# Attention heads handled by fours, with two added matrix products ahead of each batch of transposes

## The chip, the cores and the metric

The program runs on the 8 cores of one Trainium2 chip. Each core computes one of 8 sequences, 512 tokens of width 128, and no core talks to another. The time is the device time of the slowest core, in microseconds.

## What is computed

Four blocks follow one another, each added to the stream: a two-layer Mamba block, a mixture-of-experts FFN, causal attention with 16 heads of width 8 and an ALiBi bias, and the same FFN once more. The change lies in the attention:

```python
k = k.reshape(b, s, H, D)            # q, v alike; H = 16, D = 8
attn = jnp.einsum('bqhd,bkhd->bhqk', q, k) * (1.0 / jnp.sqrt(jnp.float32(D)))
bias = slopes[:, None, None] * jnp.tril(rel)
bias = jnp.where(j > i, NEG_INF, bias)
attn = jax.nn.softmax(attn + bias[None], axis=-1)
y = jnp.einsum('bhqk,bkhd->bqhd', attn, v).reshape(b, s, e)
return y @ W_proj + b_proj
```

## The kernel before

Everything stays in on-chip memory after the loads. A core works on two chunks of 256 tokens (CH = 2, C = 256), that is four blocks of 128 query tokens, numbered 0 to 3. Heads go in 4 groups of 4; within a group, head g lies on partitions 32g to 32g + 31, where q and k stand as a few low and high parts of their 8 numbers.

A score is one head of one query block: the product of 128 queries with all keys up to their own block, so 128, 256, 384 or 512 columns. There are 32 scores to a chunk (AT) and 64 in all. `place(a)` gives the order: in a chunk group by group, in a group first the four heads of the lower query block, then the four of the upper one. Four scores of the same block and group are a quad; there are 16. The first chunk's quads have 128 and 256 columns in turn, the second's 384 and 512.

Score a goes through five steps on three engines:

- `pe_score` (TensorE, line 1022): a product with 32 rows, into bank a mod 3 of SCORE. It waits until the maximum of score a - 3 has been taken.
- `dve_max` (VectorE, line 1033): adds the bias, writes the negated sum to `probs` (4 buffers) and leaves its minimum in `neg_max`. Buffer a mod 4 is free when score a - 4 has been transposed.
- `act_exp` (ScalarE, line 1039): the exponential in place. Its sum goes to `row_sum`, which takes a second instruction, ACTIVATION_READ_ACCUMULATOR.
- `pe_tr` (TensorE, line 1050): one transpose for each 128 keys, into one of two TR banks.
- `evac`: the copy from the bank to `probs_T`, by ScalarE (line 1072) for even a and by VectorE (line 1074) for odd a.

When a quad is complete, `pe_pv` (line 1090) multiplies it with V: each product has 128 rows and 32 columns of the array, four heads beside one another, and a head has 8 columns of V and 24 of zeros. The result lies in a YA bank as features by tokens. The softmax's sums lie the other way, tokens on partitions. So for each group `dve_inverse` takes their reciprocals and spreads each over 32 columns, `pe_rx` (line 1109) transposes them, `act_rr` (line 1115) copies them out of the scratch bank, and `dve_yn` (line 1121) multiplies. After the four groups of a chunk, `pe_ao` (line 1129) projects: 8 products of 128 columns in full fp32, which the trace shows as 16 instructions. `dve_att_add` adds the result to the stream.

The order on each engine is written out by hand. `attention_pe` runs over the 64 scores; in round a it issues score a + 2, the transposes of a - 1 and, where a mod 4 is 3, the product with V of the quad before. Behind each round the table PLACES names further steps: the last projections of q, k and v (`pe_qk`, `pe_v`, lines 965 to 967 and 994 to 996), the layer norms (`dve_att_norm`, `dve_ffn_norm`), the routing of the next FFN, and the steps of the output. ("a", c) is the loop over the scores of chunk c, ("f", t) that over the 11 pieces of FFN tile t. VectorE's and ScalarE's loops are built the same way. Engines meet by semaphores alone.

The FFN and the q and k projections use products of 128 rows, 128 columns and 256 moving columns on numbers that are split into a high and a low part, three products for one.

## Time and profile before

| what | value |
|---|---|
| time, median of 3 runs (lowest to highest) | 476.96 us (471.41 to 486.94) |
| the profiled execution: time | 475.2 us |
| its span on the slowest core | 473.4 us |
| spans of the 8 cores | 466.1 to 473.4 us |
| TensorE busy on core 1, share of the span | 355.6 us, 75% |
| VectorE | 333.4 us, 70% |
| ScalarE | 244.5 us, 52% |
| GpSimd | 180.3 us, 38% |

The rows further down come from the profiled execution. PE is TensorE, DVE VectorE, ACT ScalarE. PEclk is the share of TensorE's full clock that was granted: 1.00 is 2.4 GHz and 0.50 is 1.2 GHz. Matmuls overlap, so what one costs is read from start to start and not from its duration. A row that ends in x16 stands for 16 instructions in a row. The times in them count from the start of the core's own span.

### The profile page before, as it was taken

The numbers are of one execution on the slowest core, as the hardware profiler recorded it, in microseconds if no ns is written. First come the engines' busy times: TensorE is split into PE (matmuls) and PEld (weight loads), VectorE is DVE, ScalarE is ACT, GpSimd is POOL, SyncE is SP. The second block draws the span as 40 slices with busy tenths as digits, with TensorE's granted clock in tenths as the row PEclk, the third lists the DMA queues.
The fourth block names the chain that finished last, engine by engine and source line by source line (L and its number), as shares of the span: only waits on it lengthen the run. The fifth ranks groups of instructions, "written<-read, shape, count | busy, mean of one in ns | idle before, by whom it ended". The sixth has DMA issues, their size and how long they took to land. (4 is left out here: it accounts for less than half of the span.)

```text
span 473.4 us, 6177 instructions; the slowest of 8 cores (466.1 to 473.4 us)
## 1 busy us (share of the span) xinstructions
PE 356.9 (75%) x1968; PEld 258.7 (55%) x1968; DVE 333.8 (71%) x815; ACT 244.1 (52%) x541; POOL 180.0 (38%) x143
## 2 busy tenths in 40 slices
PE   4756586359557764668389769889999999879996
PEld 3533244134234333334289669646656666779995
DVE  5566688987898779976885766564554658587662
ACT  1775665175736654242137746645545548634553
POOL 1080678442963296440235537501100000034554
PEclk9956888676978898598789989955555769998999
DMA  7000111100120010000300000000000000000000
GB/s 178 31 1 1 33 41 58 33 1 1 37 64 1 0 35 0 0 0 0 102 0 2 0 1 2 0 0 2 1 1 0 2 1 1 3 1 1 1 12 12
DMA packets 4306, 7.84 MB, mean 17 GB/s; under 512 B 425, under 2 KB 1961, under 8 KB 4274
## 3 DMA queue, kind: packets, MB, share of 16 engines
q1 hardware_dynamic: 4274, 7.45, 5.6%
q8 instruction: 16, 0.26, 0.2%
q14 instruction: 16, 0.13, 0.1%
HBM read 7.18 MB, written 0.26 MB: 16 GB/s over the span
## 5 line engine op out<-in xcount | busy, mean ns | idle before, releaser
L872 POOL TENSOR_TENSOR hidden_lo<-hidden,hidden_hi 128x512 fp32r<-128x512 f32 x44 | 57.0, 1298 | 152.1 <-ACT hidden_hi L851 152.1
L531 PE MATMUL bank<-bc_split,row_select 128*128 128x256 f32 x128 | 46.3, 456 | 66.8 <-DVE state_c L610 63.3
L601 DVE TENSOR_TENSOR_SCAN drive_then_state<-bank,drive_then_state 128x256 f32<-128x256 f32 x128 | 81.8, 700 | 21.0 <-POOL drive_then_state L591 16.2
L591 POOL TENSOR_TENSOR drive_then_state<-dtu,b_rows 128x1024 f32<-128x1024 f32 x32 | 75.5, 2361 | 49.3 <-ACT b_rows L564 48.3
L554 PE MATMUL bank<-state_c,ident 128*128 128x512 f32 x128 | 78.4, 741 | 0.0
L574 ACT ACTIVATE bank<-dt,a_neg 128x256 f32<-128x256 f32 x128 | 55.4, 466 | 38.3 <-DVE drive_then_state L601 37.9
L531 PEld LDWEIGHTS bank<-bc_split,row_select 128*128 128x128 f32 x128 | 26.3, 237 | 88.5 <-DVE state_c L610 68.4
L788 PE MATMUL bank<-ffn_xT_hi,ffn_w_hi 128*128 128x256 f32 x176 | 52.8, 300 | 0.0
L851 ACT ACTIVATE hidden_hi<-hidden 128x512 fp32r<-128x512 f32 x44 | 27.8, 631 | 47.0 <-PE bank L807 37.7
L863 DVE TENSOR_TENSOR silu_gate<-silu_gate,bank 128x512 f32<-128x512 f32 x44 | 30.1, 685 | 30.0 <-ACT silu_gate L846 29.9
L790 PE MATMUL bank<-ffn_xT_lo,ffn_w_hi 128*128 128x256 f32 x176 | 51.2, 291 | 0.0
L789 PE MATMUL bank<-ffn_xT_hi,ffn_w_lo 128*128 128x256 f32 x176 | 51.1, 290 | 0.0
L1050 PE MATMUL bank<-ident,probs 128*128 128x128 f32 x160 | 42.4, 377 | 1.1 <-ACT probs L1039 1.0
L1074 DVE COPY probs_T<-bank 128x128 f32<-128x128 f32 (+3 forms) x32 | 15.7, 490 | 33.6 <-PE bank L1050 33.6
L610 DVE TENSOR_TENSOR state_c<-drive_then_state,bank 128x1024 f32<-128x1024 f32 x32 | 38.4, 1199 | 0.6 <-PE bank L531 0.6
L1039 ACT ACTIVATE probs<-probs,neg_max 128x128 f32<-128x128 f32 (+3 forms) x64 | 35.4, 554 | 6.3 <-DVE neg_max L1033 6.0
L554 PEld LDWEIGHTS bank<-state_c,ident 128*128 128x128 f32 x128 | 28.0, 240 | 19.4 <-issue 18.5
L788 PEld LDWEIGHTS bank<-ffn_xT_hi,ffn_w_hi 128*128 128x128 f32 x176 | 34.9, 199 | 0.5 <-issue 0.4
L789 PEld LDWEIGHTS bank<-ffn_xT_hi,ffn_w_lo 128*128 128x128 f32 x176 | 35.1, 199 | 0.2 <-issue 0.2
L846 ACT ACTIVATE silu_gate<-bank 128x512 f32<-128x512 f32 x44 | 26.1, 592 | 17.3 <-PE bank L790 17.1
L790 PEld LDWEIGHTS bank<-ffn_xT_lo,ffn_w_hi 128*128 128x128 f32 x176 | 34.9, 198 | 0.0
L1022 PE MATMUL bank<-qk_parts 32*128 32x128 f32 (+3 forms) x64 | 34.5, 549 | 0.0
(189 smaller groups left out, 708.7 us busy)
## 6 DMA issues: line engine op xcount, KB each, us to landing
ffn_w_raw<-in_wffn SPq DMA_DIRECT2D x11, 384.0 KB, 3.3
w_in<-in_win SPq DMA_DIRECT2D x2, 256.0 KB, 3.5
probs<-in_wqk SPq DMA_DIRECT2D x1, 512.0 KB, 3.6
row_params<-in_rows SPq DMA_DIRECT2D x1, 396.0 KB
stream<-in_x SPq DMA_DIRECT2D x2, 128.0 KB, 3.3
w_out<-in_wout SPq DMA_DIRECT2D x1, 256.0 KB
probs<-in_rel SPq DMA_DIRECT2D x1, 256.0 KB, 3.7
ffn_w_raw<-in_wp SPq DMA_DIRECT2D x1, 256.0 KB, 5.0
```

The lines of the kernel that those rows point to most:

```text
L531: m = e.matmul(bank[:, i * C:(i + 1) * C], id2[:, n:n + 1].to_broadcast([P, P]), bc[:, k % 2, :], start=True, stop=True)
L554: m = e.matmul(Y[:], ident[:], hc[:, g % 2, i, :], start=(j == 0 and i == 0), stop=(j == PAIRS - 1 and i == 1))
L574: m = e.activation(DECAY[i][:, hh * C:(hh + 1) * C], dt[:, k % 2, hh, :], ACT.Exp, scale=aneg[:, n:n + 1])
L591: e.tensor_tensor(pair[:, :, :, 1:], over_n, over_h, ALU.mult).then_inc(drive_done, 1)
L601: m = e.tensor_tensor_scan(row[:, 1:], DECAY[i][:, hh * C:(hh + 1) * C], row[:, 1:], start, ALU.mult, ALU.add)
L610: e.tensor_tensor(hc[:, g % 2].rearrange("p n (h t) -> p n h t", h=H), pair, over_h, ALU.mult).then_inc(cmul_done, 1)
L788: e.matmul(out_, w[0], xh[:, q, :], start=start, stop=False)
L789: e.matmul(out_, w[1], xh[:, q, :], start=False, stop=False)
L790: return e.matmul(out_, w[0], xl[:, q, :], start=False, stop=stop)
L872: e.tensor_tensor(hl[:, g % 2, :], hf[:, g % 3, :], f32(hh_[:, g % 2, :]), ALU.subtract).then_inc(lo_done, 1)
L1039: e.activation(pn[:, a % 4, 0:n], pn[:, a % 4, 0:n], ACT.Exp, bias=nm[:, a:a + 1], scale=-1.0, accum_out=rs[:, a:a + 1]).then_inc(aexp_don ...
L1050: m = e.transpose(TR[a % 2][:, kb * P:(kb + 1) * P], pn[:, a % 4, kb * P:(kb + 1) * P], ident[:])
```

## The change

Scores are issued by quads. In round a with a mod 4 equal to 2, `pe_scores` issues all four scores of the next quad, one behind another, into four SCORE banks; the one of head g waits for the maximum of head g in the quad before. The product with V of the previous quad follows it at once. The transposes of each score keep their turn.

Transposes now fill a bank before it is copied. A batch is 4 scores at 128 columns, 2 at 256, 1 at 384 and 512. With 4 + 8 + 16 + 16 that makes 44 batches, so 44 copies where there were 64. ScalarE copies three batches of four, VectorE each fourth (`n % 4 == 3`). TR are now banks 5 and 4.

Ahead of the first transpose of each batch `pe_tr` issues two products of 128 rows, 128 columns and 256 moving columns, of w_qk_hi with itself (line 1081 of the changed kernel), into the TR bank that the transposes overwrite. They wait for the copy of the batch before the last, and not for the exponential. That is 88 products, and nothing reads them.

The ninth column of each head's V is 1, so the product with V yields the softmax's sum too, and the exponential no longer sums. For each group `act_copy_y` copies the result from YA, `pe_yq` transposes it (two transposes), and `dve_yn` takes the reciprocal of the sums and multiplies 8 columns of each head. For each chunk `pe_yx` transposes back (two transposes), `act_yx` copies, and `pe_ao` projects with 2 products in place of 8. `dve_inverse`, `pe_rx` and `act_rr` are gone. The zeroing of V on GpSimd becomes three instructions. The PLACES of the output steps and of the next FFN's routing shift, in the second FFN by one or two pieces to the front.

```diff
+        ("a", 1): ((6, "pe_yq", 3), (9, "pe_yx", 0), (11, "pe_ao", 0), (14, "pe_yq", 4), (15, "pe_fx", 2),
+                   (19, "pe_logits", 2), (22, "pe_yq", 5), (26, "pe_ct", 2), (30, "pe_yq", 6),),
+        ("f", 2): ((0, "pe_yq", 7), (1, "pe_yx", 1), (2, "pe_ao", 1), (4, "pe_fx", 3), (5, "pe_logits", 3), (7, "pe_ct", 3),),
...
+                   (12, "act_copy_y", 0), (12, "act_qk", 1, 2), (13, "act_qk", 1, 3), (18, "act_qk", 1, 4),
+                   (19, "act_qk", 1, 5), (20, "act_copy_y", 1), (20, "act_qk", 1, 6), (22, "act_qk", 1, 7),
+                   (28, "act_copy_y", 2),),
+        ("a", 1): ((4, "act_copy_y", 3), (10, "act_yx", 0), (12, "act_copy_y", 4), (16, "act_fx", 2),
+                   (20, "act_copy_y", 5), (22, "act_route", 2), (27, "act_cc", 2), (28, "act_copy_y", 6),),
...
-        SCORE, TR, YA = banks[0:3], banks[3:5], banks[5:7]
+        SCORE, TR, YA = banks[0:4], (banks[5], banks[4]), banks[6]
...
-            e.memset(V[:], 0.0).then_inc(att_setup, 1)
+            e.memset(V[:, :, :, :, 0:DH], 0.0).then_inc(att_setup, 1)
+            e.memset(V[:, :, :, :, DH:DH + 1], 1.0).then_inc(att_setup, 1)
+            e.memset(V[:, :, :, :, DH + 1:], 0.0).then_inc(att_setup, 1)
...
+            for g in range(G4):
+                wait(e, max_done, G4 * (quad - 1) + g + 1)
+                rws = slice(32 * g, 32 * g + 32)
+                e.matmul(SCORE[g][:, 0:P * (qb + 1)], qk[rws, 0, gr, qb * P:(qb + 1) * P], qk[rws, 1, gr, 0:P * (qb + 1)],
+                         start=True, stop=True).then_inc(score_done, 1)
...
-                         accum_out=rs[:, a:a + 1]).then_inc(aexp_done, 1)
+            e.activation(pn[:, a % 4, 0:n], pn[:, a % 4, 0:n], ACT.Exp, bias=nm[:, a:a + 1], scale=-1.0).then_inc(aexp_done, 1)
...
+            for quad in range(CH * AT // G4):
+                qb = place(G4 * quad)[2]
+                step = max(1, G4 // (qb + 1))
+                out_ += [(G4 * quad + g, min(step, G4)) for g in range(0, G4, step)]
...
+        def on_act(n):
+            return n % 4 != 3
...
+            batch = batch_of(a)
+            first = BATCHES[batch][0]
+            if a == first:
+                if batch >= 2:
+                    e.wait_ge(*evac_of(batch - 2))
+                if batch == 0:
+                    e.wait_ge(s1_done, CH * FP)
+                if batch == 1:
+                    e.wait_ge(oevac_done, CH)
+                for _ in range(2):
+                    e.matmul(TR[batch % 2][:, 0:C], qkh[:, 0, 0, :], qkh[:, 0, 0:2, :], start=True, stop=True)
             e.wait_ge(aexp_done, a + 1)
-            if a >= 2:
-                e.wait_ge(*evac_of(a - 2))
-            if a == 1:
-                e.wait_ge(oevac_done, CH)
+            at = (a - first) * (qb + 1) * P
             for kb in range(qb + 1):
-                m = e.transpose(TR[a % 2][:, kb * P:(kb + 1) * P], pn[:, a % 4, kb * P:(kb + 1) * P], ident[:])
+                m = e.transpose(TR[batch % 2][:, at + kb * P:at + (kb + 1) * P], pn[:, a % 4, kb * P:(kb + 1) * P], ident[:])
...
+        def evac(e, batch):
+            first, count = BATCHES[batch]
+            c, gr, qb, g = place(first)
+            n, quad = P * (qb + 1), first // G4
+            e.wait_ge(tr_done, first + count)
             wait(e, pv_done, quad - 1)
-            dst, src = PT[:, quad % 2, g, 0:n], TR[a % 2][:, 0:n]
-            if on_act(a):
+            dst = PT[:, quad % 2, g:g + count, 0:n]
+            src = TR[batch % 2][:, 0:count * n].rearrange("p (g t) -> p g t", g=count)
...
+        def act_copy_y(e, group):
+            e.wait_ge(pv_done, SC * (group + 1))
+            wait(e, yn_done, group)
+            e.activation(yu, YA[:, group % 2 * C:group % 2 * C + C], ACT.Copy).then_inc(yu_done, 1)
...
+            for q in range(SC):
+                m = e.transpose(s2.bank[:, q * P:(q + 1) * P], yu[:, q * P:(q + 1) * P], ident[:])
...
+            src = s2.bank[:, 0:C].rearrange("p (q g d) -> p q g d", q=SC, g=G4)
+            e.reciprocal(ri[:], src[:, :, :, DH:DH + 1]).then_inc(ri_done, 1)
             e.wait_ge(ri_done, group + 1)
-            wait(e, rr_done, group)
-            e.tensor_copy(rx, ri[:, part].rearrange("p (q g o) -> p q g o", q=SC, o=1).to_broadcast([P, SC, G4, 32]))\
-                .then_inc(rx_done, 1)
-        def pe_rx(e, group):
-            e.wait_ge(rx_done, group + 1)
-            s2.claim(e, ("rr", group))
-            for q in range(SC):
-                m = e.transpose(s2.bank[:, q * P:(q + 1) * P], rx[:, q].rearrange("p g d -> p (g d)"), ident[:])
+            if gr == 0:
+                wait(e, yx_done, c)
+            dst = yq[:, :, gr * G4 * DH:(gr + 1) * G4 * DH].rearrange("p q (g d) -> p q g d", g=G4)
+            e.tensor_tensor(dst, src[:, :, :, 0:DH], ri[:].to_broadcast([P, SC, G4, DH]), ALU.mult).then_inc(yn_done, 1)
...
+            for s in range(SC):
+                m = e.transpose(s2.bank[:, s * P:(s + 1) * P], yq[:, s, :], ident[:])
...
+                m = e.matmul(b.bank[:, s * D:(s + 1) * D], yn[:, s * P:(s + 1) * P], w_p, start=True, stop=True)
...
+            pe_scores(e, 0)
             for a in range(CH * AT):
                 c, t = divmod(a, AT)
-                if a + 2 < CH * AT:
-                    pe_score(e, a + 2)
+                quad = a // G4
                 if a:
                     pe_tr(e, a - 1)
-                if a >= G4 and a % G4 == PV_AT:
-                    pe_pv(e, a // G4 - 1)
+                if a % G4 == 2:
+                    if quad + 1 < CH * AT // G4:
+                        pe_scores(e, quad + 1)
+                    if quad:
+                        pe_pv(e, quad - 1)
```

The first piece of order is TensorE's, in the second chunk of the attention, before. probs are the scores and probabilities, qk_parts q and k, ffn_w_raw with ident the reciprocals of the sums.

```order
L1022 MATMUL bank<-qk_parts 128x384
L1050 MATMUL bank<-ident,probs 128x128 x4
L1090 MATMUL bank<-probs_T,v_padded 32x128 x12
L1109 MATMUL bank<-ident,ffn_w_raw 128x128 x2
L1022 MATMUL bank<-qk_parts 128x384
L1050 MATMUL bank<-ident,probs 128x128 x4
L1022 MATMUL bank<-qk_parts 128x384
L1050 MATMUL bank<-ident,probs 128x128 x3
```

The same place in the changed kernel:

```order
L1081 MATMUL bank<-w_qk_hi 128x256 x2
L1085 MATMUL bank<-ident,probs 128x128 x4
L1023 MATMUL bank<-qk_parts 128x384 x4
L1120 MATMUL bank<-probs_T,v_padded 32x128 x12
L1135 MATMUL bank<-ident,ffn_w_raw 128x128 x2
L1081 MATMUL bank<-w_qk_hi 128x256 x2
L1085 MATMUL bank<-ident,probs 128x128 x4
L1081 MATMUL bank<-w_qk_hi 128x256 x2
L1085 MATMUL bank<-ident,probs 128x128 x3
```

A score no longer stands between each two sets of transposes; the four of a quad stand together with the product with V behind them, and two products of w_qk_hi stand ahead of each set.

The second place is VectorE's at the end of the attention and the start of the second FFN. Before (silu_gate and hidden are the FFN's, stream the sum that the norm needs):

```order
L1099 RECIPROCAL row_sum_inv<-row_sum 128x8
L1102 COPY ffn_w_raw<-row_sum_inv 128x256
L863 TENSOR_TENSOR silu_gate<-silu_gate,bank 128x512
L867 TENSOR_TENSOR hidden<-bank,silu_gate 128x512
L863 TENSOR_TENSOR silu_gate<-silu_gate,bank 128x512
L867 TENSOR_TENSOR hidden<-bank,silu_gate 128x512
L863 TENSOR_TENSOR silu_gate<-silu_gate,bank 128x512
L867 TENSOR_TENSOR hidden<-bank,silu_gate 128x512
L1121 TENSOR_TENSOR att_out_T<-bank,ffn_w_raw 128x256
L863 TENSOR_TENSOR silu_gate<-silu_gate,bank 128x512
L867 TENSOR_TENSOR hidden<-bank,silu_gate 128x512
L1138 TENSOR_TENSOR stream<-stream,bank 128x256
```

And in the changed kernel:

```order
L1143 RECIPROCAL row_sum_inv<-bank 128x8
L1148 TENSOR_TENSOR att_out<-bank,row_sum_inv 128x2x32
L861 TENSOR_TENSOR silu_gate<-silu_gate,bank 128x512
L865 TENSOR_TENSOR hidden<-bank,silu_gate 128x512
L1143 RECIPROCAL row_sum_inv<-bank 128x8
L1148 TENSOR_TENSOR att_out<-bank,row_sum_inv 128x2x32
L861 TENSOR_TENSOR silu_gate<-silu_gate,bank 128x512
L865 TENSOR_TENSOR hidden<-bank,silu_gate 128x512
L861 TENSOR_TENSOR silu_gate<-silu_gate,bank 128x512
L865 TENSOR_TENSOR hidden<-bank,silu_gate 128x512
L1174 TENSOR_TENSOR stream<-stream,bank 128x256
```

The last group's result and the sum to the stream stand one FFN piece earlier.

## Rows read from the trace of the kernel before

**Rows 1.** Span and mean granted clock of two cores.
```profile
core 0: 467.0 us, clock 0.834
core 1: 473.4 us, clock 0.819
```

**Rows 2.** The page's second part, core 1: granted clock in 40 slices, in tenths.
```profile
PEclk9956889799977698698689889955555769998999
```

**Rows 3.** Line 1033, the maxima, core 1, second chunk: durations, first and last start.
```profile
L1033 DVE CUSTOM_DVE_ANT_0 probs<-bank,alibi x32: 546/619/692, 351.6 to 404.3; 128x384 f32<-128x384 f32 x16, 128x512 f32<-128x512 f32 x16
```

**Rows 4.** Busy time by stretch, core 1, then granted clock and DMA share.
```profile
305.80:351.60 45.80, 43.07 (x193) 26.81 (x192) 24.85 (x119) 24.50 (x92) 4.59 (x10) 0.54 0.00 1
351.60:405.30 53.70, 51.92 (x364) 32.51 (x364) 35.73 (x131) 31.06 (x87) 0.00 (x0) 0.73 0.01 2
374.20:387.80 13.60, 13.60 (x88) 8.80 (x88) 6.54 (x27) 7.24 (x21) 0.00 (x0) 0.50 0.00 1
```

**Rows 5.** The same for core 0.
```profile
351.10:397.90 46.80, 45.67 (x363) 28.74 (x362) 34.71 (x128) 30.09 (x84) 0.00 (x0) 0.83 0.01 1
373.60:387.20 13.60, 13.23 (x141) 8.46 (x141) 11.79 (x49) 10.74 (x32) 0.00 (x0) 1.00 0.01 2
```

**Rows 6.** TensorE in order of time, core 1, first chunk: start, us, instruction.
```profile
320.57 0.58 PE L1022 MATMUL bank<-qk_parts 32*128 32x256 f32 x1
321.07 0.47 PE L1050 MATMUL bank<-ident,probs 128*128 128x128 f32 x1
321.48 1.08 PE L1090 MATMUL bank<-probs_T,v_padded 128*32 128x128 f32 x16
322.49 0.58 PE L1022 MATMUL bank<-qk_parts 32*128 32x256 f32 x1
...
323.49 0.41 PE L966 MATMUL bank<-att_xT_hi,w_qk_lo 128*128 128x256 f32 x1
323.70 0.41 PE L967 MATMUL bank<-att_xT_lo,w_qk_hi 128*128 128x256 f32 x1
```

**Rows 7.** TensorE in order of time, core 0, second chunk, at clock 1.00.
```profile
387.03 0.49 PE L1022 MATMUL bank<-qk_parts 32*128 32x512 f32 x1
387.45 0.66 PE L1050 MATMUL bank<-ident,probs 128*128 128x128 f32 x4
388.04 0.44 PE L1022 MATMUL bank<-qk_parts 32*128 32x384 f32 x1
388.40 0.66 PE L1050 MATMUL bank<-ident,probs 128*128 128x128 f32 x4
...
390.08 0.86 PE L1090 MATMUL bank<-probs_T,v_padded 128*32 128x128 f32 x24
390.87 0.44 PE L1022 MATMUL bank<-qk_parts 32*128 32x384 f32 x1
```

**Rows 8.** The first three scores, core 1.
```profile
305.31 0.33 PE L1022 MATMUL bank<-qk_parts 32*128 32x128 f32 x3
```

**Rows 9.** Groups by line and shape, core 0, 304 to 400 us.
```profile
L1039 ACT ACTIVATION_READ_ACCUMULATOR probs<-probs,neg_max 128x1 f32 x64 | 12.2, 190 | 0.0
```

**Rows 10.** VectorE in order of time, core 1, second chunk.
```profile
368.90 0.48 DVE L129 BATCH_NORM_STATS2 ffn_ln_bn<-stream 128x6 f32<-128x128 f32 x2
...
372.28 0.55 DVE L1033 CUSTOM_DVE_ANT_0 probs<-bank,alibi 128x384 f32<-128x384 f32 x1
...
372.76 0.69 DVE L1074 COPY probs_T<-bank 128x512 f32<-128x512 f32 x1
```

**Rows 11.** TensorE, core 1, in the second FFN: the output projection.
```profile
416.50 1.95 PE L1129 MATMUL bank<-ffn_w_raw,att_out_T 128*128 128x128 f32 x16
418.21 0.36 PE L788 MATMUL bank<-ffn_xT_hi,ffn_w_hi 128*128 128x256 f32 x1
418.41 0.28 PE L789 MATMUL bank<-ffn_xT_hi,ffn_w_lo 128*128 128x256 f32 x1
418.53 0.28 PE L790 MATMUL bank<-ffn_xT_lo,ffn_w_hi 128*128 128x256 f32 x1
```

163 lines of the change are left out of this document (72 added, 91 removed).

## The prediction

> **What bounds the kernel now.** I began with the spans. Core 1 sets the time with 473.4 us; core 0 runs the same program in 467.0 us, and the granted clock differs with the time, 0.819 against 0.834 [rows 1]. The page's clock line says where: a run of fives in the attention, from 2.4 down to 1.2 GHz, with a short rise in the middle [rows 2]. The attention goes from about 305.8 us (first maximum) to about 405.3 (last exponential); the second chunk's 32 scores begin at 351.6 us [rows 3, 4]. The two chunks take 45.8 us at a mean level of 0.54 and 53.7 us at 0.73, 99.5 us in all. TensorE is busy for 43.1 and 51.9 us of them, VectorE for 24.9 and 35.7, ScalarE for 24.5 and 31.1 [rows 4]. So TensorE bounds this stage.
>
> The level matters there. From 374.2 to 387.8 us core 1 is at 0.50 and starts 88 matmuls; core 0 spends an equal time on the same part of the program at 1.00 and starts 141 [rows 4, 5]. Core 0's second chunk takes 46.8 us against 53.7.
>
> The order of time shows what a score costs. At the low level: score to transpose 0.50 us (256 columns), transpose and way to the next score 0.41, product with V and way out 1.01, a 256-column product after another 0.21 [rows 6]. At the high level: score of 512 columns 0.42, four transposes and way out 0.59, score of 384 columns 0.36, product with V 0.79 [rows 7], and a 256-column product 0.12 [rows 11]. A transpose alone is 0.21 or 0.11 (128 columns, twice the time of the split products). What is left of 0.41 and 0.59 is the way from a full-size instruction to a 32-row one, about 0.20 low and 0.15 high; a score likewise carries about 0.2 us or more beyond its columns. These are paid 64 times now, once for each score.
>
> **The change, part by part, for a group of 8 scores on TensorE.** There are 4 groups in a chunk.
>
> Before, first chunk, low level: 4 scores of 128 columns at 0.40 (0.50 less its 128 columns) and 4 of 256 at 0.50, 3.6 us; 12 transposes, 2.5; 8 ways out, 1.6; two products with V, 0.6 (half of the columns) and 1.01, 1.6; the reciprocals, 0.4. That is 9.7 us, 39 for four groups, and 45 with 8 projections of q and k at about 0.8. Measured: 45.8, so the tally can be trusted.
>
> After: one score block for four. The trace shows three 32-row scores of 128 columns issued together that take 0.33 us in all [rows 8]. I take four to cost what one costs, since they lie on different rows of the array. If each waits for its own maximum they don't overlap; the upper bound is four times the price of the columns. I take the lower, because the maxima of the quad before are mostly old by then. The group is then 0.9 (scores) + 2.5 + 0.4 (two ways out) + 1.6 + 0.4, and 6 added products at 0.21, 1.3: 7.1 us low. At the high level the same list gives 4.1.
>
> Second chunk, high level: 16 transposes for 512 columns and 12 for 384, 3.1 us; scores 0.42 + 0.36, 0.8; ways out 0.3; products with V 0.79 + 1.05, 1.8; the transposes of the output 0.2; 16 added products at 0.12, 1.9. Sum 8.1. Before it is 3.1 + 3.1 (eight scores) + 1.2 + 1.8 + 0.2 = 9.4. At the low level after is 14.8 and before 16.6. So at an equal level the added products eat most of what the fours save: 1.9 of 3.2 us. The change is worth its price mainly if it lifts the level.
>
> **The level.** On core 1 the clock stayed at 0.50 while TensorE was never idle, but mostly waited out ways between small and full-size products [rows 4]. At 1.00 in the second chunk it did transposes, scores and products with V, and no full-size product between them [rows 7]. After, the low-level group of the first chunk holds 2.5 us of transposes and 1.3 us of full-size products in 7.1 us, where before it was 2.5 in 9.7; the second chunk's holds 9.3 in 14.8, before 6.0 in 16.6. I expect the level to rise in the first chunk once the layer norm is over, and to stay up.
>
> The Trainium skill's page "TensorE: Matmul & The Clock Gate", Part 4, says that the clock's release "doesn't engage" for transposes, which would leave the added products to do it alone; by that rule this stage stays low, and the time is that of the slow rival below. The trace disagrees so far: core 0 held 1.00 for 13.6 us on transposes, scores and products with V [rows 5, 7].
>
> **First chunk.** The first 10 us go as now: table load, the first FFN's last sum, and the norm, of which one costs VectorE 3.4 us (368.9 to 372.3) with TensorE waiting [rows 10]. The other 35.8 us are TensorE's. At the low level they shrink by 4 x 2.6 = 10.4 to 25.4, or to 28 if the new order leaves gaps. At the high level TensorE needs 4 x 4.1 + 3, under 20, and VectorE and ScalarE bind: 24.9 and 24.5 us busy in the chunk now, of which VectorE loses half of its copies and ScalarE the 32 reads of the sum. That read is 0.19 us each, 12.2 in all, about half of it hidden behind the next instruction [rows 9]. I take 24.5, between the two, nearer to VectorE's load: 34.5 us against 45.8, gain 11.3. Bounds 31 and 38.
>
> **Second chunk.** The fours bring a new wait. VectorE's maximum of a quad's third score needs the transpose of the quad before's third, and in front of it stands its copy of the quad's last batch, which needs that quad's fourth transposes; TensorE needs the third and fourth maximum before it can issue the next quad's last scores. For 512 columns the circle is: two scores' transposes with added products 1.36 us, copy 0.69, two maxima 1.38, scores 0.42, product with V 1.05, gaps 0.1: 5.0 us. For 384 it is 4.1. A group takes 9.1 us instead of the 8.1 of TensorE's sum. Behind the waiting score stand the product with V and the next transposes; ScalarE's copies wait for those. Four groups: 36.4. Besides stand the norm, 3.4, and the routing, split and projection of the next FFN, some 2.2 by estimate from the short instructions: 42. The start still at the low level costs 1.5. I take 43.5 against 53.7, gain 10.2. Bounds: 38 (TensorE's sum alone) and 50 (waits at each quad as long as a norm).
>
> **The rest.** In the second FFN the projection holds TensorE for 1.7 us (416.50 to 418.21) [rows 11]; two products of four take 0.4: gain 1.3. The same in the second chunk lies within its sum. The three zeroing instructions on GpSimd lie in front of low parts in the first FFN, where GpSimd has slack: nothing, at most 1 us if that cover is gone. The copies of 512 columns in place of 128 or 256 are fewer, counted in the loads above.
>
> **The sum.** 99.5 becomes 78. The gain is 11.3 + 10.2 + 1.3 = 22.8 us. The profiled execution took 475.2 us, 1.8 over its span, which gives 452.4. The median shown is 476.96, so a new median should lie near 453. I predict 453 us. A difference of about 2%, that is under 467.4, can be told from no change here.
>
> **Rivals.**
> 1. *The level rises only in the second chunk.* For it: the first chunk never left 0.54 now, and its projections of q and k, full-size too, did not lift it. Price: 37.5 instead of 34.5 us, 456 us.
> 2. *The hand-over by fours costs more.* Each quad exposes one more exponential and its semaphores, 0.9 us, because TensorE stands before the fourth score while ScalarE runs dry: 16 times, 14 us, 467 us. For it: VectorE and ScalarE are 87% and 79% busy at the high level now [rows 5], so there is little slack; against it, they lose copies and reads.
> 3. *No new wait binds and the level is up from the first quad.* TensorE's and VectorE's sums alone: 31 + 38 us, 69 in place of 78: 443.5 us.
> 4. *Slower: the level stays at 0.50, and the added products are pure cost.* 88 of them at 0.21 are 18.5 us on TensorE. The chunks are then 38 and 4 x 14.8 + 4, 63 us, 101 in all, which is 475.5 us if the scores of a quad overlap; if each waits for its maximum, three more scores' columns for each quad make 13 us, 488. The middle is 481. It decides from the point where nearly the whole stage is low. Against it: rows 5 and 7.
>
> **How the numbers follow.** Forecast 0.44, rival 1 0.20, rival 2 0.18, rival 3 0.12, rival 4 0.06. The likeliest is 453. The range goes from 442, a little below rival 3, to 468, just over rival 2: it leaves out rival 4 and tails, about 1 in 7. Faster by over 2%: all of the forecast, rivals 1 and 3, and somewhat over half of rival 2, 0.86. Within 2%: the rest of rival 2 and half of rival 4, 0.10. Slower: 0.04.
>
> **What would show it.** Right: the clock line has nines through the second chunk and most of the first; scores appear as x4; the first chunk takes near 34.5 us and the second near 43.5; no READ_ACCUMULATOR rows; TensorE's waits in the second chunk are for neg_max ahead of scores, near 1 us for each quad; core spans within 3 us. Wrong: fives through the first chunk (rival 1), waits of 2 us at each quad (rival 2), or a stage of 100 us at 0.50 (rival 4).

## The result, and the profile after

The changed kernel takes 458.5 us (median of 4 runs, 455.5 to 465.8) where the kernel before took 477.1 in the same comparison: a ratio of 0.963, with a 95% interval of 0.951 to 0.975. The forecast was 453 us (442 to 468). In some executions of any kernel here the cores of one die run at a lower clock and the time is some per cent longer; from here on medians and ranges are those of the other executions, which makes the two times 458.2 and 477.0 us. The gain is 18.8 us, of a forecast of about 23.

The time is that of the slowest of 8 cores. The median of the spans of all cores falls by less, from 467.5 to 452.6 us (the kernel before over all comparisons), that is by 14.9 us; further down it is called the median core.

The profiled execution took 458.17 us. Span and clock of two cores, the first with a usual course, the second the one that sets the time; they answer to [rows 1]:

```profile
core 1: 453.2 us, clock 0.875
core 3: 456.4 us, clock 0.866
```

The granted clock in 40 slices (core 3), against [rows 2]:

```profile
PEclk9955979888987789959958988997699889989998
```

The long run of fives has gone. What is left of it in the attention is one fall in each chunk. The stretches of core 1, from its first maximum at 304.8 us (columns: stretch, length; busy us and instructions of TensorE, its weight loads, VectorE, ScalarE and GpSimd; granted clock; DMA share; GB/s), against [rows 4]:

```profile
304.80:340.20 35.40, 27.73 (x218) 19.91 (x222) 21.08 (x102) 21.26 (x53) 4.34 (x10) 0.76 0.00 1
309.10:326.20 17.10, 13.90 (x84) 9.85 (x84) 8.90 (x45) 8.62 (x22) 1.60 (x4) 0.50 0.00 1
340.20:386.30 46.10, 41.28 (x438) 31.82 (x437) 30.80 (x118) 31.66 (x65) 0.00 (x0) 0.93 0.01 1
360.30:367.20 6.90, 6.07 (x43) 4.96 (x43) 2.77 (x11) 3.21 (x7) 0.00 (x0) 0.51 0.01 2
386.30:453.20 66.90, 57.21 (x494) 54.94 (x490) 40.06 (x88) 31.70 (x56) 28.38 (x22) 0.99 0.02 5
```

The first chunk takes 35.4 us instead of 45.8, the second 46.1 instead of 53.7. In the first, TensorE is idle for 7.7 us of 35.4: it isn't the one bound any more.

Core 1 of the kernel before had a second fall of its clock in the second chunk, from 374.2 to 387.8 us, which core 3 shared in full and core 4 for 3.4 us. On core 0, with a course like the other cores', the chunks took this (the second up to the start of the last exponential, as for core 1):

```profile
304.30:351.10 46.80, 44.21 (x193) 27.31 (x193) 24.84 (x119) 24.38 (x92) 4.67 (x10) 0.51 0.00 1
351.10:398.90 47.80, 45.94 (x364) 28.78 (x363) 35.71 (x131) 31.09 (x87) 0.00 (x0) 0.84 0.01 1
```

Against that the change takes 11.4 us off the first chunk and only 1.7 off the second. The other 5.9 of core 1's 7.6 us in the second chunk are the fall that core 1 had before and has no more.

TensorE in order of time at the high level, core 1, second chunk: the counterpart of [rows 7].

```profile
378.44 0.50 PE L1081 MATMUL bank<-w_qk_hi 128*128 128x256 f32 x2
378.95 0.55 PE L1085 MATMUL bank<-ident,probs 128*128 128x128 f32 x3
379.25 0.48 PE L1081 MATMUL bank<-w_qk_hi 128*128 128x256 f32 x2
379.57 0.49 PE L1085 MATMUL bank<-ident,probs 128*128 128x128 f32 x3
379.99 0.68 PE L1023 MATMUL bank<-qk_parts 32*128 32x512 f32 x4
380.60 1.08 PE L1120 MATMUL bank<-probs_T,v_padded 128*32 128x128 f32 x32
```

Four scores of 512 columns take 0.61 us from their start to the next product, where one took 0.42. At the low level, core 1, first chunk, beside [rows 6]:

```profile
316.26 0.63 PE L1081 MATMUL bank<-w_qk_hi 128*128 128x256 f32 x2
316.69 0.41 PE L1085 MATMUL bank<-ident,probs 128*128 128x128 f32 x1
317.32 0.47 PE L1085 MATMUL bank<-ident,probs 128*128 128x128 f32 x1 [0.21 <-ACT probs L1040]
317.72 0.58 PE L1023 MATMUL bank<-qk_parts 32*128 32x256 f32 x4
318.24 1.08 PE L1120 MATMUL bank<-probs_T,v_padded 128*32 128x128 f32 x16
319.25 0.58 PE L965 MATMUL bank<-att_xT_hi,w_qk_hi 128*128 128x256 f32 x1
```

Four scores of 256 columns are over in 0.52 us, as long as one took (0.50). The two added products take 0.43.

The one large hole is at the layer norm of the second chunk. VectorE and, below it, TensorE, core 1:

```profile
357.00 0.49 DVE L129 BATCH_NORM_STATS2 ffn_ln_bn<-stream 128x6 f32<-128x128 f32 x2
...
360.38 0.69 DVE L1034 CUSTOM_DVE_ANT_0 probs<-bank,alibi 128x512 f32<-128x512 f32 x1
```

```profile
357.69 0.44 PE L1023 MATMUL bank<-qk_parts 32*128 32x384 f32 x2
361.13 1.29 PE L1023 MATMUL bank<-qk_parts 32*128 32x384 f32 x2 [3.00 <-DVE neg_max L1034]
```

Two of a quad's four scores go out; the other two need the memories (SCORE banks) of the third and fourth score before, whose maxima stand behind the norm. TensorE waits 3.0 us, the granted clock is 0.51 from 360.3 us on, which is 0.8 us before that wait ends, and the scores that come then run at 1.2 GHz. The waits of core 1's second chunk (line waited for: us, times, longest) show that this is the only such hole:

```profile
PEld bank L1023 <- DVE neg_max L1034: 4.4, 6, 3.3
DVE probs L1034 <- PE bank L1023: 3.3, 6, 0.9
PE bank L1023 <- DVE neg_max L1034: 3.0, 1, 3.0
```

Of the 4.4 us ahead of scores 3.3 are one wait; the other five share 1.1.

In the second FFN the output projection is short, as [rows 11] against this of core 1:

```profile
396.19 0.61 PE L1166 MATMUL bank<-ffn_w_raw,att_out_T 128*128 128x128 f32 x4
396.55 0.36 PE L787 MATMUL bank<-ffn_xT_hi,ffn_w_hi 128*128 128x256 f32 x1
```

From the last exponential to the end it is 66.9 us; before it was 68.1 (405.3 [rows 3, 4] to 473.4 [rows 1]).

### The profile page after: what moved, and what is told of

Read it like the earlier page. It is cut to its first block and busy times, and to the rows that moved or that the text cites. A ratio compares the mean times of both kernels' runs of the same rounds, so it can differ in the third digit from the quotient of the medians.

```text
span 456.4 us, 6134 instructions; the slowest of 8 cores (450.9 to 456.4 us)
## 1 busy us (share of the span) xinstructions
PE 327.5 (72%) x2036; PEld 249.4 (55%) x2036; DVE 323.9 (71%) x786; ACT 242.3 (53%) x480; POOL 180.0 (39%) x145
## 5 line engine op out<-in xcount | busy, mean ns | idle before, releaser
L530 PE MATMUL bank<-bc_split,row_select 128*128 128x256 f32 x128 | 44.9, 444 | 68.5 <-DVE state_c L609 65.0
L553 PE MATMUL bank<-state_c,ident 128*128 128x512 f32 x128 | 76.5, 725 | 0.0
L573 ACT ACTIVATE bank<-dt,a_neg 128x256 f32<-128x256 f32 x128 | 55.4, 466 | 38.7 <-DVE drive_then_state L600 38.4
L787 PE MATMUL bank<-ffn_xT_hi,ffn_w_hi 128*128 128x256 f32 x176 | 54.1, 307 | 0.0
L788 PE MATMUL bank<-ffn_xT_hi,ffn_w_lo 128*128 128x256 f32 x176 | 52.1, 296 | 0.0
L1040 ACT ACTIVATE probs<-probs,neg_max 128x128 f32<-128x128 f32 (+3 forms) x64 | 34.4, 556 | 9.4 <-DVE neg_max L1034 9.2
L787 PEld LDWEIGHTS bank<-ffn_xT_hi,ffn_w_hi 128*128 128x128 f32 x176 | 36.2, 206 | 0.5 <-issue 0.4
L788 PEld LDWEIGHTS bank<-ffn_xT_hi,ffn_w_lo 128*128 128x128 f32 x176 | 36.3, 206 | 0.2 <-issue 0.2
L1034 DVE CUSTOM_DVE_ANT_0 probs<-bank,alibi 128x128 f32<-128x128 f32 (+3 forms) x64 | 29.2, 485 | 10.0 <-PE bank L1023 9.7
L865 DVE TENSOR_TENSOR hidden<-bank,silu_gate 128x512 f32<-128x512 f32 x44 | 30.4, 692 | 4.9 <-PE bank L789 1.0
L844 ACT ACTIVATE silu_gate<-bank 128x512 f32<-128x512 f32 x44 | 26.1, 593 | 13.9 <-PE bank L789 13.7
L1085 PE MATMUL bank<-ident,probs 128*128 128x128 f32 x160 | 30.4, 295 | 4.1 <-ACT probs L1040 3.9
```

What stands on the lines that cost most here:

```text
L530: m = e.matmul(bank[:, i * C:(i + 1) * C], id2[:, n:n + 1].to_broadcast([P, P]), bc[:, k % 2, :], start=True, stop=True)
L553: m = e.matmul(Y[:], ident[:], hc[:, g % 2, i, :], start=(j == 0 and i == 0), stop=(j == PAIRS - 1 and i == 1))
L573: m = e.activation(DECAY[i][:, hh * C:(hh + 1) * C], dt[:, k % 2, hh, :], ACT.Exp, scale=aneg[:, n:n + 1])
L787: e.matmul(out_, w[0], xh[:, q, :], start=start, stop=False)
L788: e.matmul(out_, w[1], xh[:, q, :], start=False, stop=False)
L865: e.tensor_tensor(hf[:, g % 3, :], U[g % 2][:], sg[:, g % 2, :], ALU.mult).then_inc(prod_done, 1)
```

## The experiments

All times are medians, and the ratios are against the kernel before in the same comparison (medians of 474.4 to 477.0 us). The intervals of the ratios are wide because the kernel before itself varies, from 470 to 478 us; kernels that don't differ by much are compared by the range of their runs and by their chunks in the profile. Where a kernel leaves work out, it says so.

**1. The changed kernel without the added products.** The forecast had the level hang on them.

```diff
-                for _ in range(2):
-                    e.matmul(TR[batch % 2][:, 0:C], qkh[:, 0, 0, :], qkh[:, 0, 0:2, :], start=True, stop=True)
```

> The changed kernel without the two added products ahead of each batch; all else stays. Theory (the products lift TensorE's level): the first chunk stays at 0.50 up to its end and takes about 38 us instead of 35.0, the second starts low and takes 50, so about 466 to 470 us. Rival (the fours, the larger copies and the dropped way out lift it alone, and the products are a price): both chunks as now or shorter, 450 to 456 us, with the level up in the first chunk.

458.1 us (457.6 to 459.5), ratio 0.967 (0.956 to 0.978): on the slowest core the same as with them. Core 1 by stretches; its third row is the first part of the second chunk:

```profile
307.10:331.00 23.90, 18.64 (x111) 12.01 (x115) 13.13 (x68) 12.53 (x32) 2.00 (x5) 0.50 0.00 1
331.00:342.60 11.60, 7.83 (x87) 5.28 (x83) 6.88 (x30) 8.08 (x20) 1.88 (x4) 1.00 0.00 1
342.60:361.70 19.10, 13.43 (x156) 9.39 (x156) 14.44 (x56) 14.19 (x29) 0.00 (x0) 1.00 0.01 2
```

The level rises without the products, after a low stretch of 23.9 us instead of 17.1. The first chunk takes 36.5 us with the products out and 35.4 with them, the second 44.7 and 46.1. They give 1.1 us in one chunk and cost 1.4 in the other.

They do more behind it. Without them core 1 falls to 0.50 twice in the second chunk (361.8 to 368.6 and 375.4 to 378.8 us) and once more in the second FFN (402.6 to 409.6); with them only once, and in the FFN not at all. From the last exponential to the end it is 69.1 us at 0.93 without and 66.9 at 0.99 with them, and the median core takes 454.8 us without and 452.6 with them. So on the median core the products are worth some 2 us, and the maximum over the cores hides it: of the changed kernel's cores two, 3 and 5, begin the attention late (307.0 and 306.8 us) and fall once more in the FFN.

What TensorE did in the third of the stretches shown, by groups (busy us, mean ns, idle before):

```profile
L1083 PE MATMUL bank<-ident,probs 128*128 128x128 f32 x52 | 8.1, 279 | 3.6 <-ACT probs L1040 3.6
L1118 PE MATMUL bank<-probs_T,v_padded 128*32 128x128 f32 x80 | 3.0, 277 | 0.0
L1023 PE MATMUL bank<-qk_parts 32*128 32x512 f32 (+1 forms) x14 | 2.3, 470 | 0.0
```

Transposes, 32-row scores and 32-column products, and besides these only ten instructions of the output path, held 1.00 for 19.1 us.

**2. The kernel before with the products.** The same two, at the same places ahead of the first transpose of a batch. The wait for the exponential moves behind them, as in the changed kernel; nothing else is changed.

```diff
+            if g % max(1, G4 // (qb + 1)) == 0:
+                for _ in range(2):
+                    e.matmul(TR[a % 2][:, 0:C], qkh[:, 0, 0, :], qkh[:, 0, 0:2, :], start=True, stop=True)
```

> The kernel before with the two products ahead of the transposes at the same 44 places (first score of each set of 4, 2 or 1), scores one by one as before. Theory (products lift the level): the long run at 0.50 ends in the first chunk; the second chunk is at the high level with 9.4 + 1.9 us of TensorE for each group; 460 to 466 us. Rival (they don't, and are pure cost at 0.21 us each): 18 us more than before, 490 to 495 us.

483.8 us (482.8 to 485.5), ratio 1.022 (1.010 to 1.033). Core 1's chunks:

```profile
305.10:356.60 51.50, 49.96 (x215) 32.82 (x214) 24.88 (x120) 24.47 (x92) 4.64 (x10) 0.51 0.00 1
356.60:412.20 55.60, 55.40 (x428) 38.90 (x428) 36.20 (x131) 30.99 (x87) 0.00 (x0) 0.84 0.00 1
```

They don't lift the first chunk (0.51, and low until 374.2 us); it grows by 5.7 us against core 1 before and by 4.7 against core 0. The second chunk, at 0.84 like core 0's before, takes 55.6 us against 47.8. Where TensorE is busy for 50 of 51.5 us, an added product is pure cost: 24 of them at 0.21 and 64 at 0.12 make 12.7 us by estimate, and the median core goes from 468.2 to 480.4 us. The slowest core grows by less, because the second fall of some cores before occurs on none here.

**3 and 4. The changed kernel with its scores one by one.** Each score is issued two ahead, as before, with its own of the four memories; once with the products and once without. Main lines of the edit, which is the same in both but for the products:

```diff
-                wait(e, max_done, G4 * (quad - 1) + g + 1)
...
+            wait(e, max_done, a - G4 + 1)
...
+                if a + 2 < CH * AT:
+                    pe_score(e, a + 2)
...
-                    if quad + 1 < CH * AT // G4:
-                        pe_scores(e, quad + 1)
```

> The changed kernel with its scores issued one by one again, two rounds ahead (four SCORE banks kept; products, batches, sum column kept). Theory (the way between full-size and 32-row instructions, paid once for four, is what the fours save): 48 more ways in and out at about 0.3 us high, less some 4 us of waiting for maxima: 465 to 470 us. Rival (the wait for a whole quad's maxima costs what the fours save): 456 to 460 us, with the 3 us stop at the norm of the second chunk shorter.

> Scores one by one as in e3, and no added products. Theory (without the fours the level stays low into the second chunk, and at the low level the 88 products cost 0.21 us each): 15 to 18 us less than e3, 475 to 478 us, fives until about 370 us. Rival (it is the products between single scores that hold the level down): 458 to 462 us.

With products 493.0 us (491.3 to 494.3), ratio 1.040 (1.028 to 1.052), chunks of 49.9 and 64.3 us on core 1. Without them it is 478.8 us (477.9 to 480.0), ratio 1.009 (1.001 to 1.016). With single scores the products cost 14 us; with fours they cost nothing. In both the first chunk stays at 0.51 to 0.54, although there are four memories. The whole gain hangs on the fours: undoing them alone costs 35 us with the products and 21 without.

**5. Products in the first chunk only.**

```diff
-                for _ in range(2):
+                for _ in range(2 if c == 0 else 0):
```

> The changed kernel with the added products in the first chunk alone (24 of 88). Theory (once up, the level holds on transposes, scores and products with V): second chunk at 1.00 but for the norm, TensorE has 64 x 0.12 = 7.7 us less, about half of it on the path: 453 to 456 us. Rival (the products hold the level): fives return in the second chunk, 465 us.

456.8 us (455.3 to 457.5), 1.4 us below the changed kernel's median and overlapping its runs; the median core takes 452.8 us against 452.6. On core 6, with a course like most, the chunks are 35.4 and 44.7 us, where the changed kernel has 35.4 and 46.1 on core 1. What the second chunk saves is lost behind it, and the two kernels can't be told apart.

**6. The second chunk's norm two scores later.** VectorE does the norm after a quad's fourth maximum instead of its second, and the steps that need it move along.

```diff
-        ("a", 1): ((6, "pe_yq", 3), (9, "pe_yx", 0), (11, "pe_ao", 0), (14, "pe_yq", 4), (15, "pe_fx", 2),
+        ("a", 1): ((6, "pe_yq", 3), (9, "pe_yx", 0), (11, "pe_ao", 0), (14, "pe_yq", 4), (17, "pe_fx", 2),
...
-        ("a", 1): ((4, "act_copy_y", 3), (10, "act_yx", 0), (12, "act_copy_y", 4), (16, "act_fx", 2),
+        ("a", 1): ((4, "act_copy_y", 3), (10, "act_yx", 0), (12, "act_copy_y", 4), (18, "act_fx", 2),
...
-        ("a", 1): ((0, "dve_yn", 2), (8, "dve_yn", 3), (13, "dve_att_add", 0), (13, "dve_ffn_norm", 2),
-                   (16, "dve_yn", 4), (17, "dve_fx", 2), (20, "dve_route_a", 2), (24, "dve_route_b", 2),
+        ("a", 1): ((0, "dve_yn", 2), (8, "dve_yn", 3), (15, "dve_att_add", 0), (15, "dve_ffn_norm", 2),
+                   (16, "dve_yn", 4), (19, "dve_fx", 2), (20, "dve_route_a", 2), (24, "dve_route_b", 2),
```

> The changed kernel with the sum to the stream and the FFN norm of the second chunk two rounds later on VectorE (13 to 15, so behind the maxima of a whole quad), and the steps after it (transposes on TensorE 15 to 17, copies on ScalarE 16 to 18, low part on VectorE 17 to 19). Theory (TensorE stops for 3.0 us inside a quad's scores because the norm stands between the second and third maximum, and the level then falls for 6.8 us): the stop shrinks to 1 to 2 us and the fall may go: 453 to 456 us. Rival (the norm has to be waited for wherever it stands): 457 to 460 us.

453.1 us (452.4 to 454.6), ratio 0.957 (0.946 to 0.967). TensorE on core 3 where the norm stands now, and its second chunk:

```profile
357.68 0.66 PE L1023 MATMUL bank<-qk_parts 32*128 32x384 f32 x4
358.27 0.86 PE L1120 MATMUL bank<-probs_T,v_padded 128*32 128x128 f32 x24
```

```profile
340.20:381.50 41.30, 38.18 (x437) 29.53 (x438) 30.63 (x118) 31.67 (x66) 0.00 (x0) 1.00 0.01 1
```

The four scores go out together just before VectorE turns to the sum and the norm (from 357.8 us on), and the longest stop of TensorE there is 1.5 us, ahead of transposes that wait for an exponential. The clock is 1.00 for the whole chunk: 41.3 us instead of 45.9 on that core. But core 3 is the exception. On core 1 and the other six the clock still falls, for 3.4 us, and the chunk takes 42.6 on core 1. Core 3 falls later instead, for 6.8 us in the second FFN (397.4 to 404.2), and its span of 451.1 us is longer than six of the other seven. The median core takes 449.9 us, 2.7 less than in the changed kernel.

**7. The sum read back into the exponential.** The 64 reads that the change removes are put back, into a tile that nobody reads.

```diff
-            e.activation(pn[:, a % 4, 0:n], pn[:, a % 4, 0:n], ACT.Exp, bias=nm[:, a:a + 1], scale=-1.0).then_inc(aexp_done, 1)
+            e.activation(pn[:, a % 4, 0:n], pn[:, a % 4, 0:n], ACT.Exp, bias=nm[:, a:a + 1], scale=-1.0,
+                         accum_out=rs[:, a:a + 1]).then_inc(aexp_done, 1)
```

> The changed kernel with the exponential's own sum put back beside the ninth column of V (64 reads of the accumulator; nothing uses them). Theory (a read takes 0.1 us of ScalarE's time beside its neighbour and ScalarE is not the bound): 1 to 3 us more, 459 to 462 us. Rival (ScalarE sets the pace where the level is up): all 6 us and more, 464 us or over.

458.5 us (458.1 to 459.7), ratio 0.968 (0.961 to 0.975). The reads are there, 12.2 us as in [rows 9] (core 1):

```profile
L1040 ACT ACTIVATION_READ_ACCUMULATOR probs<-probs,neg_max 128x1 f32 x64 | 12.2, 191 | 0.0
```

The first chunk takes 0.5 to 1.1 us more. The slowest core takes nothing more that can be measured, the median core 454.9 us against 452.6, of which 1.3 us lie in the second FFN, where the clock falls once more for 3.4 us. So the removal of the reads is worth at most some 2 us.

**8. The kernel before with three scores side by side.** It has three score memories, so three scores of the next quad are issued together and the fourth one score later. The product with V moves with them, from behind the fourth score of a quad to behind the third, as in the changed kernel. Nothing else is changed.

```diff
+                if a % G4 == 3 and more:
+                    pe_score(e, G4 * (quad + 1) + 3)
...
+                if a % G4 == 2:
+                    for g in range(3 if more else 0):
+                        pe_score(e, G4 * (quad + 1) + g)
```

> The kernel before with its scores issued three and one: in round a mod 4 = 2 three scores of the next quad (the three SCORE banks allow no more) and the product with V, the fourth ahead of the next transposes; single copies, no products added, the old sum. Theory as it stands after the first four runs (the fewer ways between 32-row and full-size instructions, not the added products, lift the level): 32 ways fewer, a level that rises before the second chunk: 460 to 467 us. Rival (it takes the larger copies and the sum column too): 473 to 478 us.

Missed: 475.7 us (two executions, 473.3 and 478.0), where the kernel before takes 475.6 in the same comparison and 460 to 467 was expected. The median core takes 470.1 us, 2.6 more than before. Core 1's chunks and, of the first, TensorE's waits for maxima:

```profile
306.00:350.70 44.70, 37.52 (x198) 23.81 (x202) 24.70 (x119) 23.42 (x91) 4.65 (x10) 0.51 0.00 1
350.70:403.90 53.20, 42.44 (x389) 28.46 (x389) 36.30 (x130) 31.23 (x89) 0.00 (x0) 0.83 0.00 1
```

```profile
PEld bank L1022 <- DVE neg_max L1033: 6.5, 7, 2.4
...
PE bank L1022 <- DVE neg_max L1033: 4.4, 4, 2.2
```

And of the second, TensorE's largest wait outside the weight loads:

```profile
PE bank L1050 <- ACT probs L1039: 5.9, 9, 1.0
```

The second chunk has the level of core 0 before (0.83 and 0.84), and is compared with it. TensorE's busy time falls from 45.9 to 42.4 us, and the chunk grows from 47.8 to 53.2: what was busy is now waiting, and more. In the second chunk most of that waiting is for exponentials ahead of transposes, 5.9 us where core 0 before had 1.0, and only 2.0 for maxima. In the first chunk it is for maxima, 4.4 us.

**9. The changed kernel with single copies.** Without the products, and with a copy for each score, alternating between ScalarE and VectorE: 64 copies where experiment 1 has 44.

```diff
-                step = max(1, G4 // (qb + 1))
+                step = 1
...
-            return n % 4 != 3
+            return n % 2 == 0
```

> The changed kernel without the added products, and with one copy out of TensorE's memory per score instead of one per batch: 64 copies of 128x128 to 128x512 where there were 44, every other one on VectorE (32 instead of 11). The scores stay four at a time, and the output path is the new one. It is compared with the same kernel with batches (458.1 us). Theory A: the batches pair with the fours, because the copies on VectorE stand ahead of the maxima that give the scores free; 21 more copies of 0.3 to 0.7 us on VectorE in the circle cost 0.5 us in each of 16 quads and more where TensorE's level falls again: 466 to 476 us, second chunk 48 us or more. Rival B: the batches only save fixed parts of engines that have time to spare, and the gain comes from the fours and the new output path: 457 to 461 us, chunks of 36 and 45 us. Rival C: single copies start earlier (each transposed score leaves at once), so the hand-over gets shorter: 450 to 456 us.

462.8 us (461.3 to 464.8), ratio 0.976 (0.966 to 0.985): 4.7 us over experiment 1, and none of their runs overlap. Between theory A (466 and more) and rival B (461 at most). On core 3 the first chunk takes 38.4 us against 36.5, the second 45.8 against 44.6. The edit changes two things at once, the number of copies and VectorE's part of them, 32 instead of 11; no run parts them. The cores differ in the first chunk: five have a level of 0.60 and take 38.4 us, core 2 has 0.67 and 36.2, and cores 1 and 4 stay at 0.51. Core 1:

```profile
305.00:345.80 40.80, 32.53 (x196) 21.20 (x200) 23.56 (x115) 20.94 (x60) 4.55 (x10) 0.51 0.00 1
```

**10. And with three memories.** Experiment 9 with the memories and the order of experiment 8. Against experiment 8 only the output path and the order around it are new; against 9 the fourth memory is gone, and with it the fourth score's place beside the others.

```diff
-                wait(e, max_done, G4 * (quad - 1) + g + 1)
+                wait(e, max_done, a - 2)
...
-                e.matmul(SCORE[g][:, 0:P * (qb + 1)], qk[rws, 0, gr, qb * P:(qb + 1) * P], qk[rws, 1, gr, 0:P * (qb + 1)],
+                e.matmul(SCORE[a % 3][:, 0:P * (qb + 1)], qk[rws, 0, gr, qb * P:(qb + 1) * P], qk[rws, 1, gr, 0:P * (qb + 1)],
...
+                if a % G4 == 3 and more:
+                    pe_scores(e, quad + 1, [3])
```

> The changed kernel without the added products, with one copy per score, and with three score memories instead of four: three scores of the next quad side by side and the fourth one score later, as in the kernel before with threes (480.9 us). Against that kernel only the output path, the sums and their places in the order differ; against the earlier run with four memories and single copies (462.8 us) only the fourth memory and the single score. Theory A: the fourth memory is what takes the wait on VectorE's maxima out (with three, the third of the three waits for the third maximum, just taken: waits of TensorE on neg_max of some 7 us in the second chunk), and the output path gives the small rest: 474 to 481 us. Rival B: the new output path (no four-way product out, one copy per group instead of two steps through VectorE, the copies' order) carries it: 463 to 467 us. Between, 467 to 474 us: both have a share.

482.8 us (481.7 to 484.6), ratio 1.020 (1.011 to 1.028): 20.0 us over experiment 9, and no faster than experiment 8. The median core takes 476.1 us, 18.0 over experiment 9. Both chunks of core 0, then of experiment 9 on core 3:

```profile
302.70:348.50 45.80, 37.37 (x196) 23.83 (x200) 23.89 (x115) 20.80 (x60) 4.49 (x10) 0.51 0.00 1
348.50:400.60 52.10, 42.47 (x363) 28.19 (x367) 34.55 (x126) 27.91 (x56) 0.00 (x0) 0.74 0.00 1
```

```profile
305.00:343.40 38.40, 29.25 (x197) 19.31 (x199) 23.51 (x116) 20.75 (x60) 4.47 (x10) 0.60 0.00 1
343.40:389.20 45.80, 35.56 (x362) 25.14 (x361) 34.36 (x127) 27.85 (x58) 0.00 (x0) 0.81 0.00 1
```

The lone fourth score, core 0 of experiment 10, low level:

```profile
339.08 0.47 PE L1024 MATMUL bank<-qk_parts 32*128 32x128 f32 x1
339.48 1.12 PE L1084 MATMUL bank<-ident,probs 128*128 128x128 f32 x4
```

It takes 0.40 us, as much as all three before it do side by side (0.41); of 256 columns 0.51. That is what the fourth memory saves, and it can be seen at an equal level: with it, core 1 of experiment 9 takes 40.8 us for the first chunk at 0.51, and without it core 0 here 45.8 at 0.51. TensorE is busy for 4.8 of these 5.0 us. Its waits for maxima are longer here (4.5 us in four against 2.4 in one), but its idle time in all is the same, 8.4 and 8.3 us. The rest is the level: on core 0 it is 0.50 until 361.5 us, where on core 3 of experiment 9 it first rises at 336.6 and falls three times more. With both, the two chunks together differ by 13.7 us between these two cores; the 20.0 us of the slowest cores hold further low stretches besides, as core 2 here shows, whose second chunk has a level of 0.56 and takes 59.5 us.

**11 and 12. Later norm with products in the first chunk only, and both norms later.** The first joins experiments 5 and 6, with their edits. The second takes experiment 6 and moves the attention's norm of the second chunk as well, from behind the third maximum of a quad to behind the fourth.

```diff
-        ("a", 0): ((0, "pe_v", 0), (1, "pe_yt", 1), (6, "pe_ax", 1), (8, "pe_qk", 1, 0), (10, "pe_qk", 1, 1),
+        ("a", 0): ((0, "pe_v", 0), (1, "pe_yt", 1), (8, "pe_ax", 1), (9, "pe_qk", 1, 0), (10, "pe_qk", 1, 1),
...
-        ("a", 0): ((0, "act_out", 1), (6, "act_ax", 1), (8, "act_qk", 1, 0), (10, "act_qk", 1, 1),
+        ("a", 0): ((0, "act_out", 1), (7, "act_ax", 1), (9, "act_qk", 1, 0), (10, "act_qk", 1, 1),
...
-                   (6, "dve_att_norm", 1), (7, "dve_ax", 1), (11, "dve_qk", 1, 0), (13, "dve_qk", 1, 1),
+                   (7, "dve_att_norm", 1), (8, "dve_ax", 1), (11, "dve_qk", 1, 0), (13, "dve_qk", 1, 1),
```

> The changed kernel with the norm of the second FFN two scores later (the earlier run with this alone: 453.9 us) and with the added products in the first chunk only (that alone: 456.8 us, against 458.5). If the two savings lie in different places (the stop at the norm; the 64 products in the second chunk, where TensorE's level is up already), they add up: 451 to 453 us, second chunk 41.5 us. If the products of the second chunk fill time in which TensorE waits for the hand-over, nothing more is gained: 453.5 to 455 us. If they help to keep the level up where the norm stood, the level falls again in the second chunk: 456 us or more.

> The changed kernel with both norms on VectorE moved behind the fourth maximum of a quad: the one of the second FFN as in the earlier run (453.9 us), and that of the attention's second chunk from behind the third maximum of the second quad to behind its fourth, its transposes, copy and remainder one or two scores later. In the first chunk the fourth score of the next quad waited 1.9 us for VectorE's maximum behind the norm, and TensorE's level was 0.50 from 309.2 to 326.3 us right after it. Theory: the stop of TensorE starts the low stretch, and without it the stretch is gone or at most half as long: first chunk 31 to 33.5 us instead of 35.4, total 449.5 to 452. Rival 1: the wait moves to the transposes of the norm's result and to the projections behind it, and the level falls all the same: 453 to 455 us, first chunk 35 to 36. Rival 2: the later projections hold up the second chunk's first scores, and the time grows to 456 us or more.

The first: 454.8 us (454.2 to 455.9), ratio 0.960 (0.953 to 0.966), against 453.1 of experiment 6. The savings don't add up; in the second chunk of core 1 the level is low for 10.3 us instead of the 3.4 with products, the time of the chunk is about the same (42.3 and 42.6 us), and the median core takes 451.9 us, 2.0 more than in experiment 6.

The second: 451.3 us (450.3 to 454.1), ratio 0.953 (0.946 to 0.960), the fastest kernel of the study; its spans are 446.5 to 449.1 us against 450.9 to 456.4 of the changed kernel. Core 1:

```profile
304.00:336.60 32.60, 26.70 (x218) 19.31 (x221) 20.79 (x102) 21.07 (x53) 4.31 (x10) 0.79 0.01 2
336.60:377.90 41.30, 38.18 (x441) 29.53 (x437) 30.62 (x118) 31.69 (x66) 0.00 (x0) 1.00 0.01 1
308.30:321.90 13.60, 12.18 (x79) 8.72 (x78) 8.04 (x44) 7.54 (x20) 1.60 (x4) 0.50 0.00 1
```

The time is as expected, the mechanism only in part. The first chunk loses 2.8 us, but its low stretch begins where it did (4.3 us after the first maximum, in both) and is 13.6 us long instead of 17.1, not half. So the stop at that norm (310.7 to 312.6 us in the changed kernel, the fall from 309.2) doesn't start the fall; it stands in it and lengthens it. The second chunk is at 1.00 on all cores, and the fall comes later here too: 6.8 us at 0.50 in the second FFN (393.6 to 400.4), so from the last exponential to the end it is 69.5 us against 66.9.

## Why the prediction came out as it did

The medians lay the gain out in single steps (us). The second pair of columns is the median core, over the same executions. The kernel before is taken over the comparisons of the experiments, 27 executions, so its time is 475.4 us here and not 477.0:

| kernel | time | step | median core | step |
|---|---|---|---|---|
| before | 475.4 | | 467.5 | |
| before, threes (exp. 8) | 475.7 | +0.3 | 470.1 | +2.6 |
| new output path, threes, single copies (10) | 482.8 | +7.1 | 476.1 | +6.0 |
| with the fourth memory, so fours (9) | 462.8 | -20.0 | 458.1 | -18.0 |
| with batches of copies (1) | 458.1 | -4.7 | 454.8 | -3.3 |
| with the added products: the change | 458.2 | +0.1 | 452.6 | -2.2 |
| second chunk's norm later (6) | 453.1 | -5.1 | 449.9 | -2.7 |
| both norms later (12) | 451.3 | -1.8 | 447.6 | -2.3 |

Steps of under 3 us in the first pair lie within the range of the runs.

The forecast of 453 us is 5 us under the 458.2 measured. (Its sum, 22.8 us off the median of 476.96, would give 454.2.) Its steps:

- *TensorE bounds the attention, and its level matters.* Right. On core 1 the whole gain but 1.2 us of the FFN's and 1 us ahead of the attention is in the two chunks, 18.0 us. The forecast's base was that core, with its second fall, and 5.9 of the 18.0 us are this fall; core 0's second chunk, which the prediction gives as 46.8 us beside 53.7, ends there at the last maximum, and up to the last exponential it is 47.8.
- *Four scores side by side cost what one does.* Right at the low level (0.52 us against 0.50) and undersized at the high one: 0.61 for 512 columns against 0.42.
- *"I expect the level to rise in the first chunk once the layer norm is over, and to stay up."* It rises, on core 1 at 326.2 us. It doesn't stay up: it falls again at the second chunk's norm, for 6.9 us. This is the step that failed in part, and most of what is missing in the second chunk. In the first chunk the rise can't be read from the time: the prediction's own sum at the low level, 10 us and 25.4, gives 35.4 as well.
- *"The change is worth its price mainly if it lifts the level"*, by the share of transposes and added full-size products. The rise came, but not by the products: without them it comes too (experiment 1), and on the kernel before they don't bring it (2). It came only with fours on four memories: with threes the first chunk stays at 0.51 (8, 10), and so it does, at up to 0.54, with four memories and single scores (3, 4); with both it is at 0.60 on most cores (9), and at 0.67 with batches (1). Whether the fewer ways or the fewer waits lift the level isn't separated, since the fours take out both. And "mainly" was too much: on core 1 of experiment 9 the first chunk took 40.8 us at 0.51, 6.0 less than core 0's before, with no rise and no products.
- *The rule on transposes, and the slow rival.* By the Trainium skill's page "TensorE: Matmul & The Clock Gate", Part 4, the release of the clock "doesn't engage" for transposes. By that rule the stage would have stayed low without the added products, and experiment 1 disagrees: it held 1.00 for 19.1 us in which transposes made up 8.1 of TensorE's 13.4 busy us and the rest was 32-row and 32-column products and the ten small instructions. No run has transposes alone. The slow rival, a stage at 0.50, didn't happen.
- *First chunk 34.5 us.* 35.4 measured, within its bounds. The load that it took as the bind, VectorE's and ScalarE's, was only part of it: each is busy for about 21 of the 35.4 us, the reads of the sum, put back, cost at most about 1 us of the chunk (7), and the stop at the norm with what follows it costs 2.8 (12).
- *Second chunk 43.5 us.* 46.1 measured. The working's 42 without the low start is near what experiment 12 reaches, 41.3; that is luck, since two terms in it are wrong and cancel. The hand-over circle through VectorE, taken as binding in each quad, shows only 1.1 us of waits outside the norm. TensorE's own sum was undersized: 8.1 us a group makes 32.4, and 34.6 with the next FFN's parts, where TensorE is busy for 38.2 at 1.00 (12). Two added products take 0.32 us there and not 0.24, and the fours 0.61. The norm was priced at the 3.4 us that VectorE works, "with TensorE waiting"; the rows show VectorE alone, and in the kernel before TensorE was busy for 3.1 of those 3.4 us on core 1. The stop of 3.0 us is new with the fours. It came with a fall of the level, and taking it out shortened the chunk by 3.5 us on core 1 and 4.6 on core 3 (6).
- *The added products: 1.9 us a group in the second chunk.* Four groups make 7.6; leaving them out took 7.0 us off TensorE's busy time and 1.4 off the chunk. Two things can explain this, and no run parts them: they fill time in which TensorE waits anyway, and the level is low for 10.2 us without them and for 6.9 with them.
- *Second FFN 1.3 us.* 1.2 measured. It is small beside what the level does there: 66.9 us at 0.99 in the changed kernel, 69.1 at 0.93 in experiment 1.
- *The other rivals.* Rival 1 (the level rises only in the second chunk, 456 us) lies nearer to the time than the forecast, but the level rose in the first. Rival 3 (it is up from the first quad) didn't happen. Rival 2 (0.9 us more at each quad, 467 us) isn't there: one long wait, not sixteen short ones. Of the signs that the prediction named, the waits near 1 us for each quad and the core spans within 3 us (they differ by 5.5) didn't show.

Open: what makes the level fall 4.3 us after the first maximum on core 1 in both the changed kernel and experiment 12 (and 7 us after it on cores 3 and 5 of the changed kernel), and why a fall left out in the second chunk turns up in the second FFN (core 3 in experiment 6, all cores in 12). No run separates these.
